# Vertex degrees by VectorE row sums in the prologue, and the lo half of a later class ahead of GpSimd's layer norm

### What is the reference?

```python
h = relu(layernorm(x))                      # x: [16, 512, 128]
h = relu(adj @ (h @ Wg0 + bg0))
h = relu(adj @ (h @ Wg1 + bg1))
for p in range(1, 5):                       # LSTM over windows of p tokens
    wins = h[:, :nw * p].reshape(16 * nw, p, 128)
    h[:, p - 1::p] = lstm_last(Wih[p-1], Whh[p-1], bias[p-1], wins)
x = x + h
h = relu(layernorm(x))
A_norm = adj + eye(512)
deg = A_norm.sum(axis=0) + A_norm.sum(axis=1) - diagonal(A_norm)
A_hat = A_norm * rsqrt(deg)[:, None] * rsqrt(deg)[None, :]
h = A_hat @ h                               # then linear, batch norm, relu, linear, batch norm
x = x + h
```

### What does the change do?

The degrees are no longer summed by TensorE. `adj` is loaded so that partition p holds rows 4p to 4p + 3, and VectorE sums, in the prologue, the raw rows, the hi and lo parts of the transpose, and the masked diagonal, each with one reduction; GpSimd adds the four and takes the power. The chunks of `A_hat` move to turns 5, 9, 12 and 17. On GpSimd a norm whose statistics belong to turn s goes behind the `later_class` of turn s + 1, where that turn has one. In the prologue the statistics of batch 1 stand one norm later, and the `x1` loads wait for the sums in place of the matmuls.

```diff
-DEG_SUM, DEG_TOKENS, DEG_POW, DINV_DIAG, DINV_ROWS = 3, 3, 4, 5, 7
-HAT_CHUNK = (8, 11, 14, 17)
+DINV_DIAG, DINV_ROWS = 2, 4
+HAT_CHUNK = (5, 9, 12, 17)
+def makes_parts(slot):
+    return slot < N_SLOTS and TURNS[slot][2] >= 3 and TURNS[slot][3] + 1 < TURNS[slot][2]
+NORMS_AFTER = [[at for at in (slot - 1, slot) if at >= 0 and makes_parts(at + 1) == (at < slot)] for slot in range(N_SLOTS)]
...
-                     ("bank", 7), (LIN1, 0), (LIN1, 1), (LIN0, 2), ("bank", 8), (AGG0, 3), (AGG1, 0), ("bank", 9),
-                     (LIN0, 3), (LIN1, 2), (AGG1, 1), ("bank", 10)]
+                     ("bank", 7), (LIN1, 0), (LIN1, 1), (LIN0, 2), ("bank", 8), ("deg", DEG_ROWS), (AGG0, 3), ("deg", DEG_HI), (AGG1, 0), ("bank", 9),
+                     (LIN0, 3), (LIN1, 2), ("deg", DEG_LO), (AGG1, 1), ("bank", 10)]
...
+                    + [(LIN1, 3), ("bank", 11), ("deg", DEG_DIAG), (AGG1, 2), ("bank", 12)]
...
                 if p >= 3 and step + 1 < p:
                     later_class(r, chain, p, step + 1)
-                for kind, n in PRE_AFTER[slot]:
-                    if kind == "stats":
-                        norm_pre(n)
-                for kind, n in POST_AFTER[slot]:
-                    if kind == "stats":
-                        norm_post(n, y_post)
-                if slot == DEG_POW:
...
+                for at in NORMS_AFTER[slot]:
+                    for kind, n in PRE_AFTER[at]:
+                        if kind == "stats":
+                            norm_pre(n)
+                    for kind, n in POST_AFTER[at]:
+                        if kind == "stats":
+                            norm_post(n, y_post)
...
-            sp.dma_start(adj_raw[:, :, :], adj.rearrange("(c p) s -> p c s", p=P)).then_inc(adj_in, 16)
+            sp.dma_start(adj_raw[:, :, :], adj.rearrange("(p c) s -> p c s", c=CHUNKS)).then_inc(adj_in, 16)
...
+            def deg_part(i):
+                if i == DEG_DIAG:
+                    dve.wait_ge(consts_ready, 3)
+                    for c in range(CHUNKS):
+                        last = nc.vector.tensor_tensor(deg_fix[:, c, :], adj_raw[:, c, c::CHUNKS], ident[:, :], ALU.mult)
...
+                src = {DEG_ROWS: adj_raw, DEG_HI: adj_t[0], DEG_LO: adj_t[1], DEG_DIAG: deg_fix}[i][:, :, :]
...
+                nc.vector.reduce_sum(deg[:, i, :], src, AX.X).then_inc(deg_ready, 1)
...
-                        last = nc.tensor.transpose(ps[:, c * P:(c + 1) * P], adj_raw[:, c, i::CHUNKS], ident[:, :])
+                        last = nc.tensor.transpose(ps[:, c::CHUNKS], adj_raw[:, c, i::CHUNKS], ident[:, :])
...
-                    for c in range(CHUNKS):
-                        nc.tensor.matmul(post_ps[:, :], ones_f[:, :], adj_raw[:, c, :], start=c == 0, stop=False)
-                        for part in adj_t:
-                            nc.tensor.matmul(post_ps[:, :], ones_r[:, :], part[:, c, :], start=False, stop=False)
-                    for c in range(CHUNKS):
-                        last = nc.tensor.matmul(post_ps[:, c * P:(c + 1) * P], ones_f[:, :], deg_fix[:, c, :],
-                                                start=False, stop=c == CHUNKS - 1)
```

More of the change, by code:

```diff
@@ L122 @@
                if (n < LEFT or kind in ("turn", "stats", "norm")) and len(ORDER) * (n // PER_ROUND + 1) + spots[n % PER_ROUND] == slot] for slot in range(N_SLOTS)]
-DEG_SUM, DEG_TOKENS, DEG_POW, DINV_DIAG, DINV_ROWS = 3, 3, 4, 5, 7
-HAT_CHUNK = (8, 11, 14, 17)
+DINV_DIAG, DINV_ROWS = 2, 4
+HAT_CHUNK = (5, 9, 12, 17)
+DEG_ROWS, DEG_HI, DEG_LO, DEG_DIAG = range(4)
 SPLITS = (AGG0, LIN0, LIN1, AGG1, "turn", "agg")
+def makes_parts(slot):
+    return slot < N_SLOTS and TURNS[slot][2] >= 3 and TURNS[slot][3] + 1 < TURNS[slot][2]
+NORMS_AFTER = [[at for at in (slot - 1, slot) if at >= 0 and makes_parts(at + 1) == (at < slot)] for slot in range(N_SLOTS)]
 def batch_of(r, chain, sub):
@@ L179, in build @@
         dinv = sb("dinv", [P, CHUNKS])
-        deg = sb("deg", [P, CHUNKS])
+        deg = sb("deg", [P, 4, CHUNKS])
         hat = pair("hat", [P, CHUNKS, T])
@@ L250, in build @@
         wg_hi, wg_ready = sem("wg_hi"), sem("wg_ready")
-        fix_part, fix_ready, deg_mm, deg_part, deg_ready = (
-            sem("fix_part"), sem("fix_ready"), sem("deg_mm"), sem("deg_part"), sem("deg_ready"))
+        diag_part, deg_ready, deg_sum = sem("diag_part"), sem("deg_ready"), sem("deg_sum")
         dinv_ready, dscale_ready, dinv_mm, hat_part, hat_ready = (
@@ L285, in build @@
         BANK_AT = {kind_i: k for k, kind_i in enumerate(BANKS)}
-        PROLOGUE = ([("stats", 0), ("stats", 1), ("bank", 0), ("norm", 0), ("bank", 1), ("bank", 2), ("bank", 3),
+        PROLOGUE = ([("stats", 0), ("bank", 0), ("norm", 0), ("stats", 1), ("bank", 1), ("bank", 2), ("bank", 3),
                      ("norm", 1), ("stats", 2), (AGG0, 0), ("rows", 0), ("bank", 4), ("rows", 1), (AGG0, 1), (LIN0, 0),
                      ("bank", 5), ("norm", 2), ("stats", 3), ("bank", 6), (LIN0, 1), (AGG0, 2), ("norm", 3),
-                     ("bank", 7), (LIN1, 0), (LIN1, 1), (LIN0, 2), ("bank", 8), (AGG0, 3), (AGG1, 0), ("bank", 9),
-                     (LIN0, 3), (LIN1, 2), (AGG1, 1), ("bank", 10)]
+                     ("bank", 7), (LIN1, 0), (LIN1, 1), (LIN0, 2), ("bank", 8), ("deg", DEG_ROWS), (AGG0, 3), ("deg", DEG_HI), (AGG1, 0), ("bank", 9),
+                     (LIN0, 3), (LIN1, 2), ("deg", DEG_LO), (AGG1, 1), ("bank", 10)]
                     + [(kind, n) for kind, n in IN_PROLOGUE if kind == "stats"]
-                    + [(LIN1, 3), ("bank", 11), (AGG1, 2), ("bank", 12)]
+                    + [(LIN1, 3), ("bank", 11), ("deg", DEG_DIAG), (AGG1, 2), ("bank", 12)]
                     + [(kind, n) for kind, n in IN_PROLOGUE if kind == "norm"]
@@ L384, in _ @@
                     norm_pre(n)
+            pool.wait_ge(deg_ready, 4)
+            nc.gpsimd.tensor_tensor(deg[:, DEG_ROWS, :], deg[:, DEG_ROWS, :], deg[:, DEG_HI, :], ALU.add)
+            nc.gpsimd.tensor_tensor(deg[:, DEG_LO, :], deg[:, DEG_LO, :], deg[:, DEG_DIAG, :], ALU.subtract).then_inc(deg_sum, 1)
+            pool.wait_ge(deg_sum, 1)
+            nc.gpsimd.tensor_tensor(deg[:, DEG_ROWS, :], deg[:, DEG_ROWS, :], deg[:, DEG_LO, :], ALU.add).then_inc(deg_sum, 1)
+            pool.wait_ge(deg_sum, 2)
+            nc.gpsimd.tensor_tensor(deg[:, DEG_ROWS, :], deg[:, DEG_ROWS, :], ones_f[:, 0:CHUNKS], ALU.add).then_inc(deg_sum, 1)
+            pool.wait_ge(deg_sum, 3)
+            nc.gpsimd.tensor_tensor(dinv[:, :], deg[:, DEG_ROWS, :], minus_half[:, :], ALU.pow).then_inc(dinv_ready, 1)
             def later_class(r, chain, q, c):
@@ L395, in _ @@
                     later_class(r, chain, p, step + 1)
-                for kind, n in PRE_AFTER[slot]:
-                    if kind == "stats":
-                        norm_pre(n)
-                for kind, n in POST_AFTER[slot]:
-                    if kind == "stats":
-                        norm_post(n, y_post)
-                if slot == DEG_POW:
-                    pool.wait_ge(deg_ready, 1)
-                    nc.gpsimd.tensor_tensor(dinv[:, :], deg[:, :], minus_half[:, :], ALU.pow).then_inc(dinv_ready, 1)
+                for at in NORMS_AFTER[slot]:
[5 more added lines that the diff above has]
+                            norm_post(n, y_post)
             for n in range(LATE, LATE + 2):
@@ L484, in _ @@
                     load_x_pre(m + 1)
-                    sp.wait_ge(deg_mm, 1)
+                    sp.wait_ge(deg_ready, 4)
                     for b in range(PER_ROUND):
@@ L609, in _ @@
                     normed(i, x_pre[:, i % 2, :], nrm[i % 2], pre_y, pre_nhi)
-                elif kind != "stats":
+                elif kind not in ("stats", "deg"):
                     pre_unit(kind, pre_number(i, kind), i, prologue_ps(i), i % 2)
@@ L821, in pre_unit @@
                 low(dst[1], src, dst[0], relu=func == ACT.Relu).then_inc(pre_lo, 1)
+            def deg_part(i):
[3 more added lines that the diff above has]
+                        last = nc.vector.tensor_tensor(deg_fix[:, c, :], adj_raw[:, c, c::CHUNKS], ident[:, :], ALU.mult)
+                    last.then_inc(diag_part, 1)
+                    dve.wait_ge(diag_part, 1)
+                if i == DEG_HI:
+                    dve.wait_ge(setup_hi, CHUNKS)
+                if i == DEG_LO:
+                    dve.wait_ge(setup_lo, CHUNKS)
+                src = {DEG_ROWS: adj_raw, DEG_HI: adj_t[0], DEG_LO: adj_t[1], DEG_DIAG: deg_fix}[i][:, :, :]
+                if i in (DEG_HI, DEG_LO):
+                    src = f32(src)
+                nc.vector.reduce_sum(deg[:, i, :], src, AX.X).then_inc(deg_ready, 1)
             for kind, i in PROLOGUE:
@@ L825, in _ @@
                     bank_lo(i)
-                    if i == len(BANKS) - 1:
-                        dve.wait_ge(adj_in, 16)
-                        dve.wait_ge(consts_ready, 3)
-                        for c in range(CHUNKS):
[L831 to L834, removed]
```

(16 more changed lines are left out.)

### What did one profiled run look like?

The page is one execution under the profiler, slowest core; times in us unless marked ns, Lnnn a source line. Parts: engine busy times, 40 slices in busy tenths (PEclk is TensorE's granted clock), DMA queues, the critical chain, the costliest instruction groups (busy, mean ns, idle before and its releaser), DMA issues.

```text
span 563.4 us, 7993 instructions
## 1 busy us (share of the span) xinstructions
PE 504.7 (90%) x2697; PEld 430.3 (76%) x2697; DVE 413.8 (73%) x957; ACT 353.2 (63%) x679; POOL 197.3 (35%) x299
## 2 busy tenths in 40 slices
PE   3998998797898999999989999999779998895866
PEld 3787787797897789988977889889557998673546
DVE  3646667788857888678578887775786888877867
ACT  3544765555567667566676575675766677456863
POOL 4502021304400647055005471440052514247940
PEclk9998999798999999999999999999999999997997
DMA  7300030000001011102011101010910000600007
GB/s 224 114 19 2 0 94 19 2 19 1 19 20 58 37 38 56 58 1 75 31 65 56 37 38 57 2 56 1 366 64 19 20 2 19 224 1 0 1 1 298
DMA packets 17837, 31.21 MB, mean 55 GB/s; under 512 B 1498, under 2 KB 6020, under 8 KB 17796
## 3 DMA queue, kind: packets, MB, share of 16 engines
q1 hardware_dynamic: 16804, 30.17, 15.7%
q10 hardware_dynamic: 992, 0.52, 0.4%
HBM read 19.16 MB, written 11.53 MB: 54 GB/s over the span
## 4 chain that ended last, share of the span: by engine, by line
PE 49%; issue 21%; DVE 12%; POOL 9%; ACT 5%; POOLq 3%; DMA 1%; DVEq 0%; ACTq 0%
PE gate_ps L1093 10%; PE gate_ps L1095 9%; PE gate_ps L1094 9%; PE pre_ps L1094 3%; PE pre_ps L1095 3%; PE pre_ps L1093 3%; POOL x_pre L371 3%; PE post_ps L1093 3%; POOL z_back L426 3%; PE post_ps L1095 2%; PE post_ps L1094 2%; POOLq L369 2%; ACT gate L651 2%; DVE cell L935 1%; PE pre_ps L1154 1%
## 5 line engine op out<-in xcount | busy, mean ns | idle before, releaser
L641 ACT ACTIVATE gate<-gate_ps,gate_bias 128x256 f32<-128x256 f32 (+2 forms) x312 | 164.0, 562 | 45.4 <-PE gate_ps L1095 43.8
L1093 PE MATMUL gate_ps<-by_class_hi,wih_hi 128*128 128x256 f32 (+2 forms) x264 | 86.5, 328 | 15.3 <-POOL by_class_lo L390 9.2
L651 ACT ACTIVATE gate<-cell 128x512 f32<-128x512 f32 (+2 forms) x88 | 45.3, 515 | 68.5 <-DVE cell L930 34.8
L1095 PE MATMUL gate_ps<-by_class_lo,wih_hi 128*128 128x256 f32 (+2 forms) x264 | 84.5, 320 | 0.0
L1094 PE MATMUL gate_ps<-by_class_hi,wih_lo 128*128 128x256 f32 (+2 forms) x264 | 84.4, 320 | 0.0
L1093 PEld LDWEIGHTS gate_ps<-by_class_hi,wih_hi 128*128 128x128 f32 x264 | 50.7, 192 | 22.9 <-POOL by_class_lo L390 10.7
L1093 PE MATMUL gate_ps<-hstep_hi,whh_hi 128*128 128x256 f32 (+2 forms) x192 | 60.7, 316 | 0.0
L1095 PE MATMUL gate_ps<-hstep_lo,whh_hi 128*128 128x256 f32 (+2 forms) x192 | 60.5, 315 | 0.0
L1094 PE MATMUL gate_ps<-hstep_hi,whh_lo 128*128 128x256 f32 (+2 forms) x192 | 60.5, 315 | 0.0
L390 POOL TENSOR_TENSOR by_class_lo<-h,by_class_hi 128x256 fp32r<-128x256 f32 (+1 forms) x40 | 36.8, 927 | 55.4 <-ACT by_class_hi L649 55.3
L1094 PEld LDWEIGHTS gate_ps<-by_class_hi,wih_lo 128*128 128x128 f32 x264 | 50.8, 192 | 3.5
(11 more groups left out here) (295 smaller groups left out, 1304.3 us busy)
## 6 DMA issues: line engine op xcount, KB each, us to landing
x_pre<-in_x SPq DMA_DIRECT2D x16, 256.0 KB, 2.7
x<-in_x SPq DMA_DIRECT2D x16, 256.0 KB, 2.7
z_spill<-z_ring SPq DMA_DIRECT2D x8, 512.0 KB, 2.7
z_back<-z_spill SPq DMA_DIRECT2D x8, 512.0 KB, 6.7
x_spill<-x SPq DMA_DIRECT2D x12, 256.0 KB, 2.0
x_back<-x_spill SPq DMA_DIRECT2D x1, 3072.0 KB, 11.2
out<-x_back SPq DMA_DIRECT2D x12, 256.0 KB, 2.3
x<-in_adj SPq DMA_DIRECT2D x1, 1024.0 KB, 6.4
```

The lines of the kernel that those rows point to most:

```text
L641: nc.scalar.activation(gate[:, tile_of(g), gt, 0:size], gate_ps[k % GATE_BANKS][:, 0:size], ACT.Tanh if gt == G_GATE else ACT.Sigmoid, bia ...
L651: nc.scalar.activation(gate[:, tile_of(g), G_GATE, 0:size], cell[:, tile_of(g), 0:size], ACT.Tanh)\
L1093: nc.tensor.matmul(ps, w[0], m[0], start=start, stop=False)
L1095: return nc.tensor.matmul(ps, w[0], m[1], start=False, stop=stop)
```

### What were the times without the change?

| what | before |
|---|---|
| median of 3 runs | 567.07 us (564.61 to 568.53) |
| profiled execution, its own time | 565.18 us |
| span of the profile | 563.4 us |
| mean granted TensorE clock | 0.973 |
| TensorE matmul busy | 504.7 us, 90% |
| VectorE busy | 413.8 us, 73% |
| ScalarE busy | 353.2 us, 63% |
| GpSimd busy | 197.3 us, 35% |
| TensorE's share of the chain that ended last | 49% |

### What happened to the run time?

New time over old: 0.986, so faster.

| what | before | after |
|---|---|---|
| median of 4 runs each | 567.04 us (564.61 to 568.53) | 559.25 us (558.05 to 559.57) |
| ratio, with its 95% interval | | 0.986 (0.9831 to 0.9889) |
| profiled execution, its own time | 565.18 us | 559.0 us |
| span of the profile | 563.4 us | 556.8 us |
| TensorE matmul busy | 504.7 us | 500.0 us |

The kernel became 7.8 us faster. 558 us was forecast.

A forecast was written before the change was run, and what follows sets the result against it. TensorE was taken to bound the kernel where the change acts; 4.5 + 6.5 - 2 = 9 us gained gave 558 us, between 552 and 564.5 us in 8 cases of 10.

The forecast's parts named there:

- the degree matmuls: TensorE from 66.29 to about 72.2 us, 5.9 us with no gap; taking them off was counted as 4.5 us gained.
- GpSimd's order: TensorE's waits for GpSimd's lo part, 9.2 us, plus 2.2 us of low clock; 6.5 of 11.4 us counted as gained.
- VectorE's sums: Prologue: three sums and the diagonal add an estimated 9 us to VectorE, about 9.7 us free; 2 us given back.
- The strongest story against a gain: Sums delay lo parts, earlier chunks hold up turns, moved norms come late: about 12 us given back, 568 us.

The follow-up runs named there:

- late chunks: Kernel after with the chunks of A_hat behind turns 9, 12, 17 and 20 instead of 5, 9, 12 and 17: 554.54 us; with the new order in round 0 alone 554.56 us.

### Why was the prediction right in its time and not in its terms?

The forecast was 558 us, from 9 us gained: 4.5 us for TensorE freed of the degree matmuls, 6.5 us for GpSimd's order, 2 us given back for VectorE's sums. The kernel after took 559.25 us against 567.04 us, 7.8 us gained. **The main cause is that two holds of the same turns are lifted together: GpSimd's lo part now comes ahead of the layer norm, and no chunk of A_hat lies behind turn 14 any more. From turn 14 to turn 16 the profiled execution gains 3.9 us on the kernel before; with the new order alone it gains 0.5 us there, and with the norm back in front but no chunk behind turn 14 1.2 us. Putting the norm back in front costs 3.8 of the 7.8 us, and a stop of TensorE of 4.9 us returns. The matmuls taken off TensorE bring 3.2 us. The new load of adj brings 2.4 us by itself, but the trace of the kernel after has only 0.8 us of it left at the first gate matmul.** The whole gain is made by turn 15 of 88, where the profiled execution was 9.4 us ahead. The direction and the place were as predicted, but three terms were mis-sized, others were missing, and the terms do not add. The errors cancelled, so that the time came out this close is luck in part.

- **The degree matmuls, predicted 4.5 us.** Sixteen matmuls of the same shapes put back in the old place cost 3.2 us (562.48 us) of the 5.9 us that they take. The reasoning held: freed there, TensorE waits for ScalarE and VectorE in the first turns. What the prediction did not see is that the old way also held VectorE: it waited 2.2 us for GpSimd's power behind turn 5, ahead of turn 6's products. (With the matmuls kept and only the work that waited moved one turn later, 562.85 us became 561.08 us, with intervals that overlap.) This wait is gone, but the change put a chunk of A_hat, 3.0 us, into the very same place, and the gain of the one went into the other. With the chunks moved to turns 9, 12, 17 and 20 the kernel takes 554.54 us, 4.7 us less than the kernel after.
- **The order on GpSimd, predicted 6.5 us.** Undone in the kernel after, it costs 3.8 us (563.06 us); alone in the kernel before, it brings nothing (567.5 us, ratio 1.0007, 0.9979 to 1.0035). The step that failed is the sentence that with the order turned the lo part waits for ScalarE's hi part alone. That is true of the lo part, but TensorE has a second hold in the same turns: VectorE made a chunk for 3.6 us ahead of turn 15's cell product, ScalarE waited 3.3 us for it with the next gates behind, and TensorE stopped for 2.2 us. The wait for GpSimd had covered that one. In its trace the order alone did gain 3.3 us between turns 8 and 19, and lost more than that behind them, 1.7 us at turn 20, where the granted clock was 0.61 for 3 us. With the order and the chunks both moved in the kernel before, 4.2 us are gained (562.85 us).
- **VectorE's sums, predicted 2 us given back.** They cost nothing: with the sums cut short the kernel takes 558.98 us. The prediction compared a total of 9 us with 9.7 us free, and took a loss for granted because TensorE had nothing to spare. The question was where the gaps lie: each long sum of 2.28 us sits in front of a lo part for which VectorE had waited 2.0 us for ScalarE. The danger was real: with every sum done twice the kernel takes 565.3 us, 6.0 us more.
- **The load of adj, not in the sum.** The new row order is needed for the sums, but it also makes adj land in 5.2 to 5.5 us instead of 6.2 to 6.6 us, and alone in the kernel before it brings 2.4 us (ratio 0.9957, 0.9932 to 0.9983). It stood in the diff, and TensorE's wait for adj at the start stood in the trace; it was read as a matter of row sums alone. About half of its lead was taken back inside the prologue: TensorE is 1.6 us ahead at 12.9 us and 0.8 us ahead from 22.7 us on. There the statistics of batch 1, which the change moved one norm later, make GpSimd's norm wait for 2.7 us (0.6 us with the load alone). This is read from traces; the move was not tried by itself.
- **The sum.** Taken one by one against the kernel after, or alone, the parts come to 3.2 + 3.8 + 2.4 = 9.4 us, not 7.8 us. With the 0.8 us that the trace leaves of the load they come to 7.8 us, which proves little where medians and ratios differ by up to 1 us. The strongest story against a gain, each sum delaying a lo part by its full length so that the time is 568 us, did not come out; only with every sum done twice does a lo part hold up TensorE (565.3 us).

What stays open: how the 1.2 us of the load grow on their way through the prologue, and what sets the clock ahead of the first turns (below); and how much of the 4.7 us of the late chunks is more than the 3.1 us that their trace shows at turn 6. Open too is a loss of 1.1 us behind turn 76: every trace with the new order in all rounds has it, and with the order turned in the first round alone it is gone from the trace of the late-chunk kernel, but the medians are the same (554.56 us against 554.54 us).

### What carries over to other kernels?

A wait is worth its length only if nothing else holds the same turns: before counting it, look at what the released engine meets next, which here was a piece of work queued on VectorE ahead of the chain's product. Work that no one needs soon goes where its engine waits anyway: three sums of 2.28 us were free in gaps of 2.0 us, while a chunk of 3.0 us ahead of a product on the chain held it for its full length, and the kernel with the chunks moved to later turns is 4.7 us faster, 3.1 us of it at that product by the traces. When a change frees a place, look at what it puts there.

### What did the runs show of the hardware?

- The 1 MB load of adj landed in 6.2 to 6.6 us with 2 KB pieces, four to a partition (four profiles), and in 5.2 to 5.5 us with one piece of 8 KB to a partition (ten profiles); the queue's packets fell from 16804 to 16420 between the kernels before and after, by 384, as 512 pieces became 128. The Trainium skill, "DMA: Bandwidth & Descriptors", section Specifications, gives 512 B as the least transfer for line rate; here 2 KB pieces were still about 1 us slower, beside the other loads of the start.
- Ahead of the first turns the granted clock of TensorE differs between executions of the same code. These rows are the stretch from 52 to 55 us in the kernel after and in the one with the matmuls put back, which are alike up to turn 3:

```profile
52.00:55.00 3.00, 3.00 (x10) 2.34 (x9) 0.69 (x1) 1.69 (x3) 0.00 (x0) 0.57 0.00 0
```

```profile
52.00:55.00 3.00, 3.00 (x15) 2.44 (x14) 1.11 (x2) 2.47 (x4) 0.00 (x0) 1.00 0.09 32
```

  TensorE had waited 1.9 us before it in both. In one it ran 10 matmuls in 3 us, near the lower of its two levels, and in the other 15, at the upper one; at turn 1 the two executions are 1.6 us apart. A single profile can thus be off by as much as a part of this change is worth, and the medians decide.
- In the holds shown here VectorE, ScalarE and GpSimd kept to the order of the program when later work was ready. The Trainium skill, "PSUM — Partial Sum Buffer", section Engine vs sequencer instructions, calls these queues strictly first in, first out, and the trace agrees: with the order alone turn 15's cell product started at 131.85 us, behind the last piece of the chunk, begun at 130.83 us, though ScalarE had finished its gates by 128.69 us.
